# Retimed first stage, a third table buffer, another split of converted and stored weights, and DMA transposes issued from ScalarE's queue

**Profile.** The page is one execution under the profiler, slowest core; times in us unless marked ns, Lnnn a source line. Parts: engine busy times, 40 slices in busy tenths (PEclk is TensorE's granted clock), DMA queues, the critical chain, the costliest instruction groups (busy, mean ns, idle before and its releaser), DMA issues.

```text
span 1545.8 us, 27155 instructions; the slowest of 8 cores (1500.1 to 1545.8 us)
## 1 busy us (share of the span) xinstructions
PE 1433.9 (93%) x7458; PEld 604.4 (39%) x7458; DVE 931.8 (60%) x1578; ACT 782.7 (51%) x2450; POOL 767.4 (50%) x1336
## 2 busy tenths in 40 slices
PE   3997679586999999999999999999999999999998
PEld 1443333232434344344443344444443444444443
DVE  3865566453777655666666656666666566666521
ACT  3222236453666655555555555555555555555410
POOL 2764465342556765444455654444466644444531
PEclk9998899887999999999999999999999999999999
DMA  9757659977889785655578854333597644332643
GB/s 214 171 147 171 135 119 161 127 113 124 169 203 215 204 235 122 149 127 141 115 207 211 215 141 128 97 96 96 139 257 196 167 97 108 96 96 55 191 134 119
DMA packets 248326, 232.19 MB, mean 150 GB/s; under 512 B 174321, under 2 KB 200178, under 8 KB 248050
## 3 DMA queue, kind: packets, MB, share of 16 engines
q1 hardware_dynamic: 239088, 198.17, 50.1%
q0 software_dynamic: 9088, 32.28, 13.8%
q10 hardware_dynamic: 2, 0.00, 0.0%
HBM read 183.44 MB, written 44.56 MB: 147 GB/s over the span
## 4 chain that ended last, share of the span: by engine, by line
PE 81%; DMA 10%; issue 2%; DVE 2%; ACT 2%; SPq 1%; POOL 1%; DVEq 0%; POOLq 0%; ACTq 0%
PE ps L693 39%; PE ps L710 21%; PE ps L724 7%; PE ps L615 6%; DMA dT<-d_sb 6%; PE ps L659 5%; PE ps L676 2%; DMA xrow<-x_attn 2%; DMA scr_q<-eo 1%; DMA xrow<-x_ffn 1%; DMA scr_gu<-wgu 1%; ACT p_sb L929 1%; SPq L388 1%; DVE negm L789 1%; DMA tab_sb<-tab 0%
## 5 line engine op out<-in xcount | busy, mean ns | idle before, releaser
L693 PE MATMUL ps<-xn_fm,wgu 128*128 128x512 bf16 x3072 | 706.6, 384 | 0.0
L929 ACT ACTIVATE p_sb<-ps,negm 128x256 bf16<-128x256 f32 x1024 | 473.5, 474 | 410.9 <-DVE negm L789 396.3
L548 POOL TENSOR_SCALAR p_sb<-p_sb,rz 128x256 bf16<-128x256 bf16 x512 | 246.3, 481 | 529.1 <-DVE rz L794 528.8
L693 PEld LDWEIGHTS ps<-xn_fm,wgu 128*128 128x128 bf16 x3072 | 286.9, 98 | 374.2 <-issue 62.6
L789 DVE TENSOR_REDUCE negm<-ps 128x4 f32<-128x1024 f32 x256 | 312.5, 1221 | 181.5 <-PE ps L659 181.1
L710 PE MATMUL ps<-h_sb,wd_sb 128*128 128x512 bf16 x1536 | 352.2, 380 | 0.0
L550 POOL TENSOR_SCALAR p_sb<-p_sb,rz,lamt 128x256 bf16<-128x256 bf16 x512 | 290.8, 568 | 0.0
L917 ACT ACTIVATE th<-ps,zbias 128x512 f32<-128x512 f32 x256 | 175.7, 686 | 159.7 <-PE ps L693 89.4
L807 DVE SCALAR_TENSOR_TENSOR hu<-th,ps 128x512 bf16<-128x512 f32 x192 | 131.2, 683 | 156.1 <-ACT th L917 156.1
L710 PEld LDWEIGHTS ps<-h_sb,wd_sb 128*128 128x128 bf16 x1536 | 143.8, 98 | 182.4 <-issue 20.3
L929 ACT ACTIVATION_READ_ACCUMULATOR p_sb<-ps,negm 128x1 f32 x1024 | 210.1, 205 | 0.0
(11 more groups left out here) (51 smaller groups left out, 604.5 us busy)
## 6 DMA issues: line engine op xcount, KB each, us to landing
wd_sb<-scr_wd SPq DMA_DIRECT2D x43, 768.0 KB, 5.8
wgu<-scr_gu SPq DMA_DIRECT2D x60, 512.0 KB, 3.7
wgu<-wgu_i POOLq DMA_DIRECT2D x36, 512.0 KB, 7.3
xrow<-x_ffn SPq DMA_DIRECT2D x32, 512.0 KB, 5.1
xt<-x_res SPq DMA_DIRECT2D x64, 256.0 KB, 3.8
out<-xt SPq DMA_DIRECT2D x64, 256.0 KB, 3.2
scr_gu<-wgu SPq DMA_DIRECT2D x24, 512.0 KB, 5.1
xrow<-x_attn SPq DMA_DIRECT2D x17, 512.0 KB, 5.8
```

The lines of the kernel that those rows point to most:

```text
L548: e.tensor_scalar(p_sb[r][:, h, 0, :], p_sb[r][:, h, 0, :], rz[:, r, 2 * h:2 * h + 1], CY, ALU.mult, ALU.mult)
L693: ins = e.matmul(ring_bank(RB[b][0]), wgu[WS[i]][:, 8 * up + k, :], xn_fm[:, k, 512 * half:512 * half + 512], start=(k == 0), stop=(k == 7))
L929: ins = e.activation(p_sb[u % 4][:, h, p, :], score_ps(u)[:, h, p, :], AF.Exp, bias=negm[:, u % 4, i:i + 1], scale=1.0, accum_out=zs[:, u ...
```

**Starting point.**

| | us |
|---|---|
| two runs | 1537.34, 1595.07 (median 1566.2) |
| profiled execution | 1547.35 |
| its slowest core, span | 1545.8 |
| spans of its cores | 1500.1 to 1545.8 |
| TensorE busy (that core) | 1433.9 (93%) |
| VectorE, ScalarE, GpSimd busy | 931.8, 782.7, 767.4 |

**Computes.**

```python
# x: (2, 16384, 1024) f32; H=16 heads, G=2 kv heads, D=64, windows of W=256 that start every 128 tokens
xn = layernorm(x)
q1, q2, k1, k2, v = xn @ Wq1, xn @ Wq2, xn @ Wk1, xn @ Wk2, xn @ Wv      # per head
q1, k1, q2, k2 = rope(...)                                               # tables of sin and cos
a = softmax(q1 k1' / 8) v - lam * softmax(q2 k2' / 8) v                  # in each window
s = a.reshape(...)[:, :Lx] @ Wout + bout
h = silu(xn @ wg') * (xn @ wu')          # wg, wu: int32 (3072, 1024), scaled by 1/127
f = h @ wd'                              # wd: int32 (1024, 3072), scaled by 1/127
out = x + s * silu(f)
```

**Change tried.** The first stage's order of projections, chunk transposes, row loads, statistics and value projections is set anew, and the rotation tables have three buffers instead of two. All gate and up tiles of the first two passes are converted from integers (48 conversions, 36 before); those of the second pass are stored to scratch (24, as before, when they were 12 of each pass), and the last two passes load them. Down-weight conversions are moved. The units after the 64th come every 49/20 beats instead of 5/2; the transposes of a pair stand 8 beats behind the unit instead of 7, and the value products 16 beats instead of 11, but for three quads. The DMA transposes (d_sb into dT, and the feed-forward rows of later passes) are issued by ScalarE instead of SyncE. The semaphores and waits of the transposes are the same.

```diff
--- before.py
+++ after.py
@@ -26,24 +26,24 @@
 
 BLK = [(0, 512), (512, 512), (1024, 512), (1536, 512), (2048, 128)]
 XSLOT = [0, 1, 2, 0, 1]
-PBS = ([(0, j) for j in range(5)] + [(1, j) for j in range(5)]
-       + [(0, j) for j in range(5, 9)] + [(1, j) for j in range(5, 9)]
+PBS = ([(0, j) for j in range(6)] + [(1, j) for j in range(6)]
+       + [(0, j) for j in range(6, 9)] + [(1, j) for j in range(6, 9)]
        + [(2, j) for j in range(9)]
        + [(b, j) for j in range(9) for b in (3, 4)])
 NPB = len(PBS)
 PB_OF = {bj: i for i, bj in enumerate(PBS)}
-V_AFTER = {13: 0, 17: 1, 26: 2, 35: 3, 37: 4}
-T_BEFORE = {1: 4, 2: 5, 3: 6, 4: 7, 10: 8, 12: 9, 14: 10, 16: 11, 19: 12, 21: 13, 23: 14, 25: 15, 26: 16,
+V_AFTER = {14: 0, 17: 1, 26: 2, 35: 3, 37: 4}
+T_BEFORE = {2: 4, 3: 5, 4: 6, 5: 7, 10: 8, 12: 9, 14: 10, 16: 11, 19: 12, 21: 13, 23: 14, 25: 15, 26: 16,
             28: 17, 30: 18, 32: 19, 34: 20, 36: 21, 38: 22, 40: 23, 42: 24}
-ST_AFTER = {5: 8, 7: 9, 9: 10, 11: 11, 13: 12, 15: 13, 17: 14, 19: 15, 21: 16,
-            23: 17, 25: 18, 27: 19, 28: 20, 30: 21, 32: 22, 34: 23, 36: 24}
-X_AT = {3: 8, 4: 9, 5: 10, 6: 11, 11: 12, 13: 13, 15: 14, 17: 15, 20: 16,
-        22: 17, 24: 18, 26: 19, 27: 20, 29: 21, 31: 22, 33: 23, 35: 24}
-TAB_AT = {15: 2, 19: 3, 28: 4}
-CAST_AT = {32: 0, 35: 1, 38: 2, 41: 3}
-WDC_AT = {14: 0, 20: 1, 26: 2}
-WDC_BEAT = {2: 3, 14: 4, 26: 5, 38: 6, 50: 7}
-WO_BEAT = 64
+T_OF = {ch: i for i, ch in T_BEFORE.items()}
+ST_AFTER = {0: 5, 1: 6, 2: 7}
+ST_AFTER.update({T_OF[ch] - 3: ch for ch in range(8, 25)})
+X_AT = {T_OF[ch - 4] + 1: ch for ch in range(8, 25)}
+TAB_AT = {3: 2, 16: 3, 19: 4}
+CAST_AT = {34: 0, 37: 1, 40: 2, 43: 3}
+WDC_AT = {12: 0, 17: 1, 22: 2, 27: 3, 32: 4}
+WDC_BEAT = {30: 5, 46: 6, 62: 7}
+WO_BEAT = 72
 Q_AT = {20: 0, 21: 1}
 NP1 = 17 + 8
 
@@ -105,11 +105,12 @@
 NB = len(BEATS)
 NU = 256
 NQD = NU // 4
-RL, RA, RT, LV = 3, 6, 7, 11
+RL, RA, RT = 3, 6, 8
+LV = lambda q: {14: 13, 15: 11, 31: 13}.get(q, 16)
 
 
 def ub(u):
-    return (15 * u) // 8 if u < 64 else 121 + (5 * (u - 64)) // 2
+    return (15 * u) // 8 if u < 64 else 121 + (49 * (u - 64)) // 20
 
 
 U_AT = {}
@@ -117,7 +118,7 @@
     U_AT.setdefault(ub(_u), []).append(_u)
 V_AT = {}
 for _q in range(NQD):
-    V_AT.setdefault(ub(4 * _q + 3) + LV, []).append(_q)
+    V_AT.setdefault(ub(4 * _q + 3) + LV(_q), []).append(_q)
 
 
 def _tenants():
@@ -144,8 +145,8 @@
 O_B = [b for b in range(NB) if BEATS[b][0] == "O"]
 O_OF = {b: i for i, b in enumerate(O_B)}
 GB = lambda i: 160 * (i // 24) + 4 * (i % 24)
-CASTS = lambda i: i < 24 or (i < 48 and i % 2 == 1)
-STORED = lambda i: i < 48 and i % 2 == i // 24
+CASTS = lambda i: i < 48
+STORED = lambda i: 24 <= i < 48
 
 
 def _gate_up_loads():
@@ -259,7 +260,7 @@
         o_wd = at[0]
         wd_sb = [sb(f"wd_sb{i}", [128, 24, 128], BF16) for i in range(3)]
         wgu += [sb(f"wgu{i + 3}", [128, 16, 128], BF16, over=o_wd + 6144 * i) for i in range(3)]
-        tab_sb = [sb(f"tab_sb{i}", [128, 2, 512], F32, over=o_wd + 6144 * i) for i in range(2)]
+        tab_sb = [sb(f"tab_sb{i}", [128, 2, 512], F32, over=o_wd + 6144 * i) for i in range(3)]
         wo_sb = sb("wo_sb", [128, 8, 8, 128], BF16)
         k_sb = sb("k_sb", [128, 2, AW], BF16)
         v_tm = sb("v_tm", [128, ACH, 128], BF16)
@@ -311,7 +312,7 @@
         s_wp = [mksem(f"s_wp{j}") for j in range(9)]
         s_wv = mksem("s_wv")
         s_wo = mksem("s_wo")
-        s_tab = [mksem(f"s_tab{i}") for i in range(2)]
+        s_tab = [mksem(f"s_tab{i}") for i in range(3)]
         s_pj = mksem("s_pj")
         s_rv = mksem("s_rv")
         s_rq = mksem("s_rq")
@@ -372,10 +373,10 @@
 
                 def load_table(b):
                     tb, tn = BLK[b]
-                    if b >= 2:
-                        e.wait_ge(s_rv, (PB_OF[0, 8], PB_OF[1, 8], PB_OF[2, 8])[b - 2] + 1)
-                    e.dma_start(out=tab_sb[b % 2][:, :, 0:tn],
-                                in_=tab[:, :, tb:tb + tn]).then_inc(s_tab[b % 2], 16)
+                    if b >= 3:
+                        e.wait_ge(s_rv, PB_OF[b - 3, 8] + 1)
+                    e.dma_start(out=tab_sb[b % 3][:, :, 0:tn],
+                                in_=tab[:, :, tb:tb + tn]).then_inc(s_tab[b % 3], 16)
 
                 def store_heads(i):
                     b, j = PBS[i]
@@ -409,7 +410,7 @@
 
                 def load_gu(i):
                     await_slot(e, i)
-                    await_store(e, i % 24 if i % 2 == 0 else i % 24 + 24)
+                    await_store(e, i % 24 + 24)
                     e.dma_start(out=wgu[WS[i]][:], in_=scr_gu[i % 24]).then_inc(s_w[WS[i]], 16)
 
                 def store_gu(i):
@@ -427,24 +428,6 @@
                     if after >= 0:
                         e.wait_ge(s_ff, FFN_OF(O_B[after]) + 1)
                     e.dma_start(out=wd_sb[s][:], in_=scr_wd[m]).then_inc(s_wd[s], 16)
-
-                def transpose_rows(ch):
-                    e.wait_ge(s_no, ch + 1)
-                    c, g = (ch - ACH) % 8, (ch - ACH) // 8
-                    e.wait_ge(s_ff, FFN_OF(160 * (g - 1) + 95) + 1)
-                    e.dma_start_transpose(out=xn_fm[:, :, 128 * c:128 * c + 128],
-                                          in_=xr[ch % 2][:]).then_inc(s_xt[ch % 2], 16)
-
-                def transpose_pair(v):
-                    qd = v // 2
-                    if v == 0:
-                        for s in range(3):
-                            e.wait_ge(s_eo[s], EO_ALL[s])
-                    if v % 2 == 0 and qd >= 2:
-                        e.wait_ge(s_av, qd - 1)
-                    e.wait_ge(s_A, 2 * v + 2)
-                    e.dma_start_transpose(out=dT[qd % 2][:, 8 * (v % 2):8 * (v % 2) + 8, :],
-                                          in_=d_sb[v % 2][:]).then_inc(s_T[v % 2], 16)
 
                 def load_xt(o):
                     pz, m = o // 8, BEATS[O_B[o]][2]
@@ -475,9 +458,6 @@
                         load_q(Q_AT[i])
                 wd_next = 0
                 for b in range(NB + 20):
-                    for v in range(NU // 2):
-                        if ub(2 * v + 1) + RT == b:
-                            transpose_pair(v)
                     for i in range(24, 96):
                         if b == GB(WPREV[i]) + 4 and not CASTS(i):
                             load_gu(i)
@@ -489,8 +469,6 @@
                             load_q(pi)
                     if b in ROWS_AT:
                         load_rows(ROWS_AT[b])
-                    if b - 6 in ROWS_AT:
-                        transpose_rows(ROWS_AT[b - 6])
                     while wd_next < len(WD_LOADS) and b >= (
                             76 + 4 * wd_next if WD_LOADS[wd_next][2] < 0 else O_B[WD_LOADS[wd_next][2]] + 1):
                         load_wd(wd_next)
@@ -519,6 +497,8 @@
 
                 def cast_gu(i):
                     await_slot(e, i)
+                    if i == 3:
+                        e.wait_ge(s_rv, PB_OF[2, 8] + 1)
                     if i in (4, 5):
                         e.wait_ge(s_rv, NPB)
                     e.dma_start(out=wgu[WS[i]][:].rearrange("p a c -> p (a c)"),
@@ -561,11 +541,9 @@
                 load_pair(0)
                 load_pair(1)
                 e.wait_ge(s_const, 1)
-                for ch in range(8):
+                for ch in range(5):
                     inverse_deviation(ch)
-                    if ch < 7:
-                        load_pair(ch + 2)
-                e.dma_start(out=wv_sb[:].rearrange("p a b -> p (a b)"), in_=wv).then_inc(s_wv, 16)
+                    load_pair(ch + 2)
                 for i in range(NPB):
                     if i in WDC_AT:
                         convert_down(WDC_AT[i])
@@ -574,6 +552,10 @@
                     rotate(i)
                     if i in ST_AFTER:
                         inverse_deviation(ST_AFTER[i])
+                        if ST_AFTER[i] in (5, 6):
+                            load_pair(ST_AFTER[i] + 2)
+                        elif ST_AFTER[i] == 7:
+                            e.dma_start(out=wv_sb[:].rearrange("p a b -> p (a b)"), in_=wv).then_inc(s_wv, 16)
                 for b in range(NB + 20):
                     for u in U_AT.get(b - RL, []):
                         scale_rows(u)
@@ -771,10 +753,10 @@
                     tn = BLK[b][1]
                     e.wait_ge(s_pj, i + 1)
                     if j == 0:
-                        e.wait_ge(s_tab[b % 2], 16 * (b // 2 + 1))
+                        e.wait_ge(s_tab[b % 3], 16 * (b // 3 + 1))
                     if i >= 2:
                         e.wait_ge(s_rq, i - 1)
-                    src, tb = ps[i % 3][:, :, 0:tn], tab_sb[b % 2]
+                    src, tb = ps[i % 3][:, :, 0:tn], tab_sb[b % 3]
                     if j < 8:
                         e.tensor_tensor(r12[i % 2][:, :, 0:tn], src, tb[:, ::-1, 0:tn], ALU.mult)
                         e.tensor_tensor(r34[i % 2][:, :, 0:tn], src, tb[:, 0:2, 0:tn], ALU.mult).then_inc(s_rv, 1)
```

(26 more changed lines are left out.)

**Effect.** Slower: a run takes 0.52% more time than it did.

| | before | after |
|---|---|---|
| median of all runs | 1537.66 us | 1547.5 us |
| lowest | 1521.12 us | 1532.06 us |
| ratio to before (95% interval) | 1 | 1.0052 (1.0029 to 1.0076) |
| profiled execution, slowest core's span | 1545.8 us | 1534.5 us |

The change makes the kernel half a per cent slower, where the prediction had 1507 us and a kernel 2% faster. The ratio leaves disturbed runs out; the profiled execution of before was a longish one, so the two spans are not to be compared by themselves; the means of the eight cores' spans are 1519.2 and 1521.8 us.

A forecast was written before the change was run, and what follows sets the result against it. The prediction took TensorE to bound the kernel after the first feed-forward pass, with gains only before about 400 us. Its terms, 27 + 10 - 7 = 30 us off the faster run's 1537, gave 1507 us, range 1475 to 1550 us.

The forecast's parts named there:

- nothing is to be had in the steady stage: From 900 to 1100 us TensorE is busy for all 200 us at clock 1.00; gain lies only before about 400 us.
- the fuller DMA of the second pass: Second pass converts and stores every tile, filling DMA more; 16 beats of lag should still cover it, no loss counted.
- 10 us from the first stage: First stage: projections wait 23.3 us for the rotation; later statistics and a third table buffer give perhaps 10 us.
- 27 us from the first gate and up pass: Before about 400 us: value products wait 34.4 us for DMA transposes; 8 beats behind instead of 4 wins 27 us.
- 7 us given back in the first gate and up pass: First pass: transposes take ScalarE's issue time, some issues several us, costing 7 us; the steady stage's added 25 us fits.
- The prediction's contrary case: Long issues stop exponentials and tanh; some 20 stall TensorE 3 us each, ending near 1570 us; slower by over 2%: 0.15.

**Why the prediction was wrong.**

The main cause: issuing the DMA transposes from ScalarE costs 2.0%, about 30 us, which is more than the new schedule saves. With the new schedule and the transposes left on SyncE the kernel took 0.9856 (0.9811 to 0.9901) of the kernel before; with both it takes 1.0052 (1.0029 to 1.0076), that is 1547.5 us by the median of all its runs. On the old schedule, moving the transposes alone made it 1.0345 (1.0263 to 1.0427).

The steps, one by one:

- That nothing is to be had in the steady stage, and all the gain before about 400 us: right. From the second gate and up pass on no stage differs by over 2.2 us between before and after. But a loss was to be had behind it: the first output stage, from about 443 us on, went from 127.7 to 134.7 us, and the prediction had no term for it.
- That the fuller DMA of the second pass would be covered: right, its gate and up stage took 194.4 us after 193.2, with the mean DMA share up from 0.60 to 0.86.
- 10 us from the first stage, by later statistics and a third table buffer: the size is right. It went from 224.2 to 214.6 us, and stayed there when the transposes were put back on SyncE (214.4). No run separates these two from the rest of the new order, so which of them did it is not shown. The projections' idle time of the whole run fell from 24.7 us to 2.7:

```profile
L597 PE MATMUL ps<-xna,w_pair 128*128 128x512 bf16 (+1 forms) x701 | 142.2, 360 | 2.7 <-ACT xna L884 1.4
```

- 27 us from the first gate and up pass, because value products stand 8 beats behind their transposes: the mechanism is there, the size is half. With the schedule alone that pass went from 225.8 to 212.4 us, 13.4 us. The value products' wait went from a mean of 20.0 us to 0.0, but the late landings (up to 23.2 us) then stopped VectorE, which may write one of two d_sb buffers only when the transpose of two pairs before has landed: that wait rose from 6.5 to 13.2 us. The prediction followed the transpose to its reader and not to the buffer that it empties. It also took the slowest core's 34.4 us for the wait, where the eight cores' mean is 20.0.
- 7 us given back in the first gate and up pass for transposes issued by ScalarE, and nothing in any later stage, since 1.24 us for each issue fits in its idle time: this is the step that failed. It is 15.6 us in that pass, 6.8 us in the first output stage, and 30 us by the ratio of the whole kernel, against a gain of 1.4%, some 22 us, from all the rest of the change. The prediction weighed ScalarE's busy share. What such a share does not show comes in three parts, and how the cost divides among them is known only roughly. First, the transposes stand in ScalarE's program order behind exponentials and evictions, so they leave 2.6 us after their data is ready, where SyncE sent them after 0.1 us. Held back by 3.0 us on SyncE's queue alone, they took the kernel from 0.9856 to 0.9971, of which a part is SyncE's loads, held back with them (5 us in the third output stage, where the changed kernel loses nothing). Second, the issue takes ScalarE's time on the chain of exponentials: five small activations for each pair, 1.06 us together, put in addition on ScalarE took it from 0.9971 to 1.0021 (0.9986 to 1.0057), a step within the overlap of the intervals. Third, an issue under load is not 1.24 us: the longest took 9.9 to 14.4 us on each of the changed kernel's eight cores. On SyncE a long issue holds up the loads behind it; on ScalarE it holds up exponentials and tanh. With the transposes one beat earlier on ScalarE the lateness fell to 0.9 us, and the kernel still took 1.0119 (1.0065 to 1.0174), as ScalarE stood idle 22.7 us per core behind issues in the first pass, on the slowest core for 25.0 us in one piece, in an execution that was the longest of six.
- The prediction's contrary case, long issues that stop exponentials and tanh, was the right direction and too high: it had some 20 issues that stop TensorE for 3 us each and 1570 us, while 2.5 issues per core take over 3 us in the changed kernel. Blocking is little of the cost there, as the one long issue of each core falls into a time in which VectorE waits for d_sb anyway: ScalarE's idle time behind issues with its input there is 5.1 us in the first pass.

The gain was lost in the 360 us after the first stage. Against the kernel with the schedule alone, the first gate and up pass gives back 15.6 us and the first output stage 6.8 us, and all the rest 3 us, by the medians of one execution of each. The Trainium skill, page "DMA: Bandwidth & Descriptors", section "Rules for kernel authors", says that spreading DMAs over issuing engines brings no bandwidth, as all run on the same 16 DMA engines, and saves only the sequencer's issue time. The runs agree on the bandwidth: both kernels of the new schedule move 232.19 MB, at a mean of 154 GB/s with the transposes on SyncE and 151 GB/s with them on ScalarE, and landings reach 23.2 and 24.6 us. The issue time that SyncE saved brought no gain that shows, and what ScalarE paid cost 2.0%.

What was ruled out as the main cause: the two d_sb buffers (a third one takes VectorE's wait from 22.0 to 4.1 us, and the ratio is 1.0045, 0.9998 to 1.0091, and the value products then wait 10.6 us instead); SyncE's loads running some 30 beats ahead (held to their old places, 1.0057); and single large transfers (cut in four, 1.0101). Long landings in the first output stage, which only kernels with ScalarE's queue have, likely cost little there: with five small activations per pair in place of the issue the stage takes 134.5 us without them, and 134.7 in the changed kernel with them. What stays open: how the 2.0% divides exactly. Of the 22.4 us lost in the first gate and up pass and the first output stage, holding the transposes back gives 10.4, the activations 7.7 more, and 4.3 us are left, all from single executions.

**What to carry to other kernels.**

A DMA's issuing engine is chosen by what stands in that engine's program order, ahead of the issue and behind it, and not by its idle share. Here ScalarE was busy for only 46.66 of the 100 us from 300 us on in the kernel before, and moving the issues there still cost 2.0%. On an engine whose work closes a loop (scores, exponentials, combine) the issue leaves late and, under load, blocks the loop. When a wait on a slow transfer is given slack, follow the transfer to both of its ends, the reader of its output and the writer who wants its input buffer back. And when a change has two parts that act on the same stretch, price each alone: here a part worth 1.4% hid under one that costs 2.0%.

**What the runs showed of the hardware.**

- The issue of a DMA transpose of 128 x 1024 bf16 holds its queue for 1.23 to 1.25 us at rest, 9.9 to 14.4 us at the longest on each core of the changed kernel, and 13.6 to 31.0 us on each core of the kernel with the transposes one beat earlier; there, on the slowest core, an issue of 26.41 us stands beside a landing of 46.79 us. At rest it lands after 3.0 us.
- From ScalarE's queue there are 2.5 landings over 10 us per core in the first output stage, against 0.1 on SyncE's queue, and 0.0 there when held back by 3.0 us. In the pass before it the count is no higher: 4.5 against 5.9. What makes the difference is not shown.
- ScalarE's queue can be issuing while activations that were handed over already still run: the issue of 26.41 us starts at 387.95 us and three more activations start after it, up to 388.99. A short issue is thus partly hidden; of the 26.41 us, 25.0 are idle time of ScalarE.
